# A longer lead for normalised blocks in the first layer and for gates in the recurrence

## The chip, the core and the metric

The kernel runs on one core of a Trainium2 chip. The core has five engines with queues of their own: TensorE (PE in the profile; its weight loads are PEld), VectorE (DVE), ScalarE (ACT), GpSimd (POOL) and SyncE (SP). They meet only at semaphores, and each engine takes its instructions in the order in which they are written. The metric is the device time of one launch, in microseconds. Before the change it is 1776.26 us, the median of three runs from 1769.29 to 1785.31.

## What is computed

The reference is a small language model's tower over 32 x 256 token numbers, with 128 channels, all in fp32. Cut to what this case needs:

```python
h = emb[x] + pos
x1, x2 = h, 0
for l in range(2):                                # LSH attention and a feed-forward part
    y1 = x1 + lsh_attention(layer_norm(x2), ...)
    y2 = x2 + gelu(layer_norm(y1) @ W1 + b1) @ W2 + b2
    x1, x2 = y1, y2
h = (x1 + x2) / 2
# the recurrence, per batch row over 256 positions
xn = layernorm(layernorm(h)) * gamma + beta
k, v = split(xn @ W_gh)
state[t] = sigmoid(-k[t]) * state[t-1] + sigmoid(k[t]) * g(v[t])   # the reference does it in logarithms
h = h + state + layernorm(h)
# a mixture of eight experts, top two, with a capacity
h = h + experts(layernorm(h))
```

In layer 0, x2 is zero, so its attention comes down to a constant row, and the kernel's first layer is the embedding, the position, one feed-forward part and statistics.

## The kernel before

8192 tokens are 64 tiles of 128; four tiles are a block of 512 tokens, and there are 16 blocks. x1 and x2 stay in SBUF. The program is a row of stages (first layer, attention, feed-forward of layer 1, recurrence, routing, experts), each written by hand for every engine, with a barrier between them. The change touches the first layer and the recurrence.

**First layer.** GpSimd gathers the rows of the embedding, one indirect DMA for each tile (L386), eight tiles a group. VectorE does for each group of two blocks group(g): add the position (L398), statistics of the eight tiles (L402) and seven small operations, the last of them at L415. ScalarE takes the square root (sqrt(g), L518), VectorE its reciprocal (root(g), L421). norm(i) normalises block i into one of two buffers f_xh (L428) and waits until turn(i-2) has read the buffer. TensorE turns the block (turn, L476, into one of two banks), ScalarE moves it out (evac, L522, f_lt), TensorE computes four hidden chunks (hidden, L484), ScalarE the gelus (L530), TensorE the output (output, L493), and VectorE adds the bias and takes statistics (residual, L435 and L440). The orders of the engines are:

- TensorE, body i: hidden(i+1), turn(i+2), output(i). output(i) waits for the gelus of block i, and for residual(i-2), since the output has two banks.
- VectorE, body i: norm(i+2), residual(i), then for even i group(i/2+2), and for odd i root((i-1)/2+2).
- ScalarE, body i: gelus(i+1), for odd i sqrt((i-1)/2+2), then evac(i+2). Square root and gelu each need their table loaded (1.28 us).

**Recurrence.** ScalarE normalises block i into one of two buffers re_xh (norm, L1394). TensorE turns it (turn, L1339, one bank); ScalarE moves it to one of NL = 3 buffers re_lt (evac, L1402). TensorE computes the two gate products (gates, L1347, two banks for each of two blocks); ScalarE makes four gate rows out of them (sigmoids, L1410, two buffers re_gate). VectorE does mix(i): two element operations (L1277, L1280) and two scans over 256 positions (L1284). TensorE turns the states back (back, L1356) and computes logit parts of the block from re_state and re_lt (logits, L1366). VectorE does residual(i): add (L1291), copy the logit parts (L1293), statistics (L1297). GpSimd meanwhile does two operations on x2 for every block, as soon as norm has read it (L1330). SP stores each finished block. The orders are:

- TensorE, body i: gates(i+1), turn(i+2), back(i), logits(i). gates(j) waits for the sigmoids of block j-2, turn(j) for evac(j-1), logits(i) for the copy in residual(i-1).
- ScalarE, body i: evac(i+2), sigmoids(i+1), norm(i+4). sigmoids(j) waits for mix(j-2), evac(j) for logits(j-3).
- VectorE: mix(0), then mix(i), residual(i-1) for i = 1 to 15, then residual(15).

Of the kernel before, what the change touches and what calls it, by code (L numbers as in the profile page):

```python
# [7 lines left out]
ALU = mybir.AluOpType  # L8
# [6 lines left out]
P = 128  # L15
# [10 lines left out]
BLK = 512  # L26
NBLK = T // BLK
# [61 lines left out]
def build(nc, a, out):  # L89
    with ExitStack() as ctx:  # L90
# [252 lines left out]
        def first_layer():  # L343

            with ExitStack() as ph:
# [7 lines left out]
                NGR = NT // GG  # L353
# [13 lines left out]
                with nc.Block() as block:  # L367
# [24 lines left out]
                    def _(dve):  # L392
# [25 lines left out]
                        def root(g):  # L418
                            w = slice(g * GG, (g + 1) * GG)
                            dve.wait_ge(s_rt, g + 1)  # L420
                            nc.vector.reciprocal(rstd[:, w], rstd[:, w]).then_inc(s_rs, 1)  # L421
                            dve.wait_ge(s_rs, g + 1)
# [36 lines left out]
                        norm(1)  # L459
                        group(1)  # L460
                        root(1)
                        for i in range(NBLK):
                            if i + 2 < NBLK:
                                norm(i + 2)
                            residual(i)
                            if i % 2 == 0 and i // 2 + 2 < NGR:
                                group(i // 2 + 2)
                            if i % 2 == 1 and i // 2 + 2 < NGR:
                                root(i // 2 + 2)

                    @block.tensor
                    def _(pe):
# [767 lines left out]
        def recurrence():  # L1240
            with ExitStack() as ph:
                def psb(name, shape, dt=F32):
                    return sb("re_" + name, shape, dt, ph)
# [1 line left out]
                def psem(name):  # L1245
                    return sem("re_" + name, ph)

                NL = 3
                xh, lt = psb("xh", [P, 2, BLK]), psb("lt", [P, NL, BLK])
                wgh, wgs = psb("wgh", [P, 2 * P]), psb("wgs", [P, 2 * P])  # L1250
                bias = psb("bias", [P, 3])
                rr = psb("rr", [P, 4, NT])
                gate = psb("gate", [P, 2, 4, BLK])
                g_, st = psb("g", [P, 2, BLK]), psb("state", [P, 2, BLK])
                s_w, s_f, s_b, s_bc, s_rr = (psem(n) for n in ("weights", "factors", "biases", "bias_columns", "summed"))
                s_xh, s_tp, s_lt, s_gh, s_sig, s_st, s_bk, s_c, s_h, s_lg, s_lo = (
# [5 lines left out]
                with nc.Block() as block:  # L1262
# [9 lines left out]
                    @block.vector  # L1272
                    def _(dve):
                        def mix(i):
                            u = i % 2
                            dve.wait_ge(s_sig, (i + 1) * NSIG)
                            nc.vector.scalar_tensor_tensor(out=g_[:, u], in0=gate[:, u, 2, :], scalar=0.5,  # L1277
                                                           in1=gate[:, u, 3, :], op0=ALU.min, op1=ALU.add).then_inc(s_c, 1)
                            dve.wait_ge(s_c, 2 * i + 1)
                            nc.vector.tensor_tensor(g_[:, u], g_[:, u], gate[:, u, 0, :], ALU.mult).then_inc(s_c, 1)  # L1280
                            dve.wait_ge(s_c, 2 * i + 2)
                            for t in range(2):
                                w = slice(t * S, (t + 1) * S)
                                nc.vector.tensor_tensor_scan(st[:, u, w], gate[:, u, 1, w], g_[:, u, w], 0.0, ALU.mult, ALU.add)\  # L1284
                                    .then_inc(s_st, 1)

                        def residual(i):
                            dve.wait_ge(s_h, i * 2 + 2)
                            dve.wait_ge(s_bk, i + 1)
                            x2b = x2[:, i * BLK:(i + 1) * BLK]  # L1290
                            nc.vector.tensor_tensor(x2b, ps[:, Y0 + i % 2, :], x2b, ALU.add).then_inc(s_rr, 1)  # L1291
                            dve.wait_ge(s_lg, i + 1)
                            nc.vector.tensor_copy(parts[:, i * 4:(i + 1) * 4, :],  # L1293
                                                  ps[:, LOG, 0:8 * E].rearrange("p (t x) -> p t x", t=4)).then_inc(s_lo, 1)
                            dve.wait_ge(s_rr, i + 1)
                            for t in range(i * 4, i * 4 + 4):
                                nc.vector.bn_stats(stats[:, t, :], x2[:, t * P:(t + 1) * P])  # L1297

                        link = Chain(dve, s_f)
                        link(nc.vector.tensor_tensor(rr[:, 0, :], rstd[:], gru_r[:], ALU.mult))  # L1300
                        link(nc.vector.scalar_tensor_tensor(out=rr[:, 2, :], in0=mean[:], scalar=-1.0, in1=rstd[:],
                                                            op0=ALU.mult, op1=ALU.mult))
                        link(nc.vector.tensor_tensor(rr[:, 3, :], rr[:, 2, :], gru_r[:], ALU.mult))
                        link(nc.vector.tensor_scalar(rr[:, 1, :], rstd[:], 1.0, None, ALU.add))
                        dve.wait_ge(s_w, 32)
                        link(nc.vector.tensor_scalar(wgs[:], wgh[:], lncol[:, 6:7], None, ALU.mult))
                        dve.wait_ge(s_b, 1)
                        nc.vector.tensor_copy(bias[:, 0:2], ps[:, LOG, 0:2])
                        nc.vector.tensor_scalar(bias[:, 2:3], ps[:, LOG, 0:1], -1.0, None, ALU.mult).then_inc(s_bc, 1)
                        nc.vector.tensor_copy(gw_sum[:], ps[:, LOG, E:2 * E]).then_inc(s_bc, 1)  # L1310
                        link(nc.vector.reciprocal(xh_share[:], rr[:, 0, :]))
                        link(nc.vector.tensor_tensor(xh_share[:], xh_share[:], rr[:, 1, :], ALU.mult))
                        nc.vector.tensor_copy(old_mean[:], mean[:])
                        mix(0)
                        for i in range(1, NBLK):
                            mix(i)
                            residual(i - 1)
                        residual(NBLK - 1)
# [14 lines left out]
                    def _(pe):  # L1333
# [41 lines left out]
                        pe.wait_ge(s_f, 5)  # L1375
                        gates(0)
                        turn(1)
                        for i in range(NBLK):
                            if i + 1 < NBLK:
                                gates(i + 1)  # L1380
                            if i + 2 < NBLK:
                                turn(i + 2)
                            back(i)
                            logits(i)

                    @block.scalar
                    def _(act):
                        nc.scalar.preload_act_table(ACT.Sigmoid)

                        def norm(i):  # L1390
                            if i >= 2:
                                act.wait_ge(s_tp, i - 1)
                            for t in range(i * 4, i * 4 + 4):
                                ins = nc.scalar.activation(xh[:, i % 2, t % 4 * P:(t % 4 + 1) * P], x2[:, t * P:(t + 1) * P],  # L1394
                                                           ACT.Identity, scale=rr[:, 0, t:t + 1], bias=rr[:, 3, t:t + 1])
                            ins.then_inc(s_xh, 1)

                        def evac(i):
                            act.wait_ge(s_tp, i + 1)
                            if i >= NL:  # L1400
                                act.wait_ge(s_lg, i - NL + 1)
                            nc.scalar.activation(lt[:, i % NL, :], ps[:, TURN, :], ACT.Identity).then_inc(s_lt, 1)  # L1402

                        def sigmoids(i):
                            act.wait_ge(s_gh, i + 1)
                            if i >= 2:
                                act.wait_ge(s_st, 2 * (i - 1))
                            for c, (bank, scale, f, b) in enumerate(((0, 1.0, ACT.Sigmoid, 0), (0, -1.0, ACT.Sigmoid, 2),
                                                                     (1, 1.0, ACT.Sigmoid, 1), (1, 1.0, ACT.Relu, 1))):
                                nc.scalar.activation(gate[:, i % 2, c, :], ps[:, G0 + 2 * (i % 2) + bank, :], f,  # L1410
                                                     scale=scale, bias=bias[:, b:b + 1]).then_inc(s_sig, 1)

                        act.wait_ge(s_f, 3)
                        norm(0)
                        norm(1)
                        evac(0)
                        norm(2)
                        evac(1)
                        norm(3)
                        act.wait_ge(s_bc, 2)  # L1420
                        sigmoids(0)
                        for i in range(NBLK - 1):
                            if i + 2 < NBLK:
                                evac(i + 2)
                            sigmoids(i + 1)
                            if i + 4 < NBLK:
                                norm(i + 4)

        recurrence()
        rstd_phase(LN_EPS)  # L1430
# [570 lines left out]
```

## Time and profile before

| | |
|---|---|
| median of three runs | 1776.26 us (1769.29 to 1785.31) |
| the profiled execution | 1780.27 us, its span 1778.2 us |
| granted TensorE clock over the span | 0.802 of 2.4 GHz |
| TensorE busy | 1239.0 us, 70% |
| VectorE busy | 1090.6 us, 61% |
| ScalarE busy | 707.7 us, 40% |
| GpSimd busy | 420.8 us, 24% |
| first layer | from the start to about 182 us |
| recurrence | about 1258 to 1384 us |

Busy shares over the whole span average over stages with different limits, so they say little here. The views to read are those of one stage: the busy time by stretch, who waited for whom, and the instructions in order of time. An entry such as "[3.51 <-DVE f_xh L428]" in the last of these says that the engine had stood idle for 3.51 us, and what ended it. Names such as f_xh and re_gate are the buffers named above; ps is PSUM; x stands for x1 or x2.

### The profile page before, as it was taken

The page shows a single profiled execution, that of the slowest core. Times are in us where ns is not written, and L with a number is a line of the kernel's source. Part 1 is how long each engine was busy: PE and PEld are TensorE (multiplying, and loading weights), DVE is VectorE, ACT ScalarE, POOL GpSimd, SP SyncE. Part 2 cuts the span into 40 slices and gives each one's busy share as a digit, 9 for nine tenths or more (in the row PEclk, how much of TensorE's full clock was granted, in tenths as well). Part 3 has the DMA queues.
Part 4 walks back from the last instruction along what each step waited for, and adds up shares of the span by engine and source line. Part 5 has one row for each costly group of instructions (what it writes and reads, how often), then busy time and mean ns, then how long its engine had stood idle before and what let it go on. Part 6 is the DMA issues. An engine that isn't in the chain of part 4 may idle for free. (4 is left out here: it accounts for less than half of the span.)

```text
span 1778.2 us, 27163 instructions
## 1 busy us (share of the span) xinstructions
PE 1239.0 (70%) x10371; PEld 912.9 (51%) x10371; DVE 1090.6 (61%) x2362; ACT 707.7 (40%) x1109; POOL 420.8 (24%) x412
## 2 busy tenths in 40 slices
PE   4789355867769586785867847799688232777774
PEld 2566244645546455463655524467466221666664
DVE  3543565877777777777687754443477757655531
ACT  3444333454534445343454412444565440223221
POOL 7700000000000000000000000750232701588887
PEclk9989756888968779787787857899777555898898
DMA  5400000000000000000000000000011302233332
GB/s 78 52 1 1 6 1 1 1 1 1 1 2 1 1 1 1 2 1 1 1 1 1 2 1 1 12 0 0 9 36 42 98 10 55 40 56 61 60 56 35
DMA packets 52348, 32.62 MB, mean 18 GB/s; under 512 B 15616, under 2 KB 48384, under 8 KB 52224
## 3 DMA queue, kind: packets, MB, share of 16 engines
q0 software_dynamic: 16128, 15.02, 6.7%
q1 hardware_dynamic: 36096, 15.89, 3.3%
q8 instruction: 84, 1.38, 0.3%
q14 instruction: 40, 0.33, 0.1%
HBM read 17.00 MB, written 13.89 MB: 17 GB/s over the span
## 5 line engine op out<-in xcount | busy, mean ns | idle before, releaser
L1205 POOL CAST at_cp<-at_cn 128x128 f32<-128x128 bf16 x64 | 16.8, 296 | 962.7 <-DVE at_cn L740 760.1
L747 DVE TENSOR_TENSOR at_ee<-ps,at_ee 128x1024 f32<-128x1024 f32 x128 | 150.8, 1219 | 66.6 <-PE ps L946 64.6
L1103 ACT ACTIVATE at_ee<-ps 128x2048 f32<-128x2048 f32 x64 | 120.1, 1877 | 76.4 <-PE ps L899 76.1
L1953 ACT ACTIVATE ex_ht<-ps,ex_bs 128x256 f32<-128x256 f32 x160 | 66.8, 470 | 204.6 <-PE ps L1904 198.8
L1782 POOL DMA_INDIRECT out_dram<-ex_yw,gather_i x80 | 127.9, 1599 | 39.6 <-issue 22.2
L946 PE MATMUL ps<-at_wm,at_ctm 32*128 32x256 f32 x1024 | 108.5, 434 | 30.4 <-DVE at_wm L760 17.1
L899 PE MATMUL ps<-at_qf,at_kf 32*128 32x256 f32 x1024 | 88.7, 466 | 41.1 <-ACT at_ee L1103 26.1
L1767 POOL DMA_INDIRECT ex_xg<-expert_rows,gather_i x80 | 80.2, 1002 | 99.7 <-DVE gather_i L1817 75.6
L920 PE MATMUL ps<-at_ee,at_cp 128*32 128x256 f32 x1024 | 98.5, 550 | 5.2 <-ACT at_mt L1127 5.2
L946 PEld LDWEIGHTS ps<-at_wm,at_ctm 32*128 32x128 f32 x1024 | 71.6, 204 | 58.2 <-DVE at_ee L747 27.1
L674 DVE TENSOR_REDUCE at_hi<-ps 128x64 f32<-128x2048 f32 x32 | 73.3, 2291 | 42.3 <-PE ps L863 42.3
L1904 PE MATMUL ps<-ex_xt,ex_we 128*128 128x256 f32 x320 | 89.2, 428 | 0.0
L1108 ACT ACTIVATE at_hits_t<-ps 128x2048 bf16<-128x2048 bf16 x32 | 60.1, 1877 | 67.3 <-PE ps L875 67.3
L899 PEld LDWEIGHTS ps<-at_qf,at_kf 32*128 32x128 f32 x1024 | 60.1, 223 | 51.7 <-ACT at_ee L1103 29.1
L1917 PE MATMUL ps<-ex_we,ex_ht 128*128 128x128 f32 x640 | 85.3, 291 | 0.0
L1917 PEld LDWEIGHTS ps<-ex_we,ex_ht 128*128 128x128 f32 x640 | 82.6, 209 | 0.1
L1822 DVE COPY ex_xt<-ps 128x256 f32<-128x256 f32 x40 | 17.0, 424 | 102.9 <-PE ps L1892 102.9
L956 PE MATMUL ps<-at_ee,at_vp 128*32 128x256 f32 x1024 | 72.9, 412 | 1.5 <-DVE at_ee L747 1.5
L688 DVE TENSOR_TENSOR at_lt<-ps,at_lo 128x2048 bf16<-128x2048 f32 x32 | 73.0, 2281 | 0.1
L1330 POOL TENSOR_TENSOR x<-x,re_rr 128x512 f32<-128x512 f32 x32 | 39.9, 1248 | 140.0 <-ACT re_xh L1394 138.7
L675 DVE TENSOR_REDUCE at_lo<-ps 128x64 f32<-128x2048 f32 x32 | 72.9, 2279 | 0.0
L1808 DVE TENSOR_TENSOR ex_one_hot<-ps,list_lo 128x2048 bf16<-128x2048 f32 x32 | 72.7, 2282 | 0.3
(295 smaller groups left out, 2828.1 us busy)
## 6 DMA issues: line engine op xcount, KB each, us to landing
out_dram<-x SPq DMA_DIRECT2D x16, 256.0 KB, 2.3
expert_rows<-ro_xh SPq DMA_DIRECT2D x16, 256.0 KB, 2.4
ex_we<-in_ew_dram SPq DMA_DIRECT2D x16, 256.0 KB, 3.5
ex_xg<-expert_rows,gather_i POOLq DMA_INDIRECT x80, 2.5
out_dram<-ex_yw,gather_i POOLq DMA_INDIRECT x80, 3.3
x<-in_emb_dram,f_ids POOLq DMA_INDIRECT x64, 3.7
f_w<-in_W_dram SPq DMA_DIRECT2D x4, 256.0 KB, 3.2
const<-in_consts_dram SPq DMA_DIRECT2D x1, 567.5 KB, 3.8
```

The costliest lines, as they stand in the source:

```text
L674: nc.vector.tensor_reduce(hi[:], rot, AX.X, ALU.max)
L675: link(nc.vector.tensor_reduce(lo_[:], rot, AX.X, ALU.min))
L688: nc.vector.tensor_tensor(hits, rot, lo_[:].unsqueeze(2).broadcast_to((P, 2 * XR, NK)), ALU.is_equal).then_inc(s_hit, 1)
L747: nc.vector.tensor_tensor(e2, ps[:, j:j + 2, :].rearrange("p b w -> p (b w)"), e2, ALU.mult)\
L899: ins = nc.tensor.matmul(ps[:, 4 + j, e * S:(e + 1) * S], kf[32 * j:32 * j + 32, v, e, b * S + t * P:b * S + (t + 1) * P], qf[32 * j:32 * ...
L920: ins = nc.tensor.matmul(d_ps[32 * j:32 * j + 32, :], cp[:, b % 2, t, h, :], ee[:, b % 2, t, h, :], start=(i == 0), stop=(i == 3))
L946: ins = nc.tensor.matmul(ps[:, j, e * S:(e + 1) * S], ctm[32 * j:32 * j + 32, e, t * P:(t + 1) * P], wm[32 * j:32 * j + 32, :], start=True ...
L1103: nc.scalar.activation(ee[:, b % 2, t, :, :].rearrange("p h w -> p (h w)"), ps[:, 4:8, :].rearrange("p b w -> p (b w)"), ACT.Exp).then_inc ...
L1767: nc.gpsimd.indirect_dma_start(out=xg[:, n % NBUF, t, :], out_offset=None, in_=rows_dram, in_offset=bass.IndirectOffsetOnAxis(ap=gather_i[ ...
L1782: nc.gpsimd.indirect_dma_start(out=out_rows, in_=yw[:, m % NBUF, t, :], in_offset=None, out_offset=bass.IndirectOffsetOnAxis(ap=gather_i[: ...
L1904: ins = nc.tensor.matmul(ps[:, 2 + pair % 3, c % 2 * S:(c % 2 + 1) * S], we1[:, e % 2, c * P:(c + 1) * P], xt[:, n % 2, :], start=True, st ...
L1917: ins = nc.tensor.matmul(ps[:, 6 + n % 2, t * P:(t + 1) * P], ht[:, n % 2, c, t * P:(t + 1) * P], we2[:, e % 2, c, :], start=(c == 0), sto ...
```

## The change

In the first layer VectorE's order is altered: norm(2) goes ahead of the loop, body i has norm(i+3) in the place of norm(i+2), and root stands first in an odd body, ahead of norm and residual. The other engines' orders there are as before.

In the recurrence TensorE's body i is gates(i+2), turn(i+3), back(i), logits(i), with gates(1) and turn(2) ahead of the loop. ScalarE's body i is evac(i+3), sigmoids(i+2), norm(i+5), with evac(2), norm(4), sigmoids(1) ahead of it. re_lt has four buffers in place of three, and re_gate three (NGATE) in place of two; sigmoids(j) now waits for mix(j-3). PSUM banks are shared out as before.

```diff
@@ first layer, VectorE
                         root(1)
+                        norm(2)
                         for i in range(NBLK):
-                            if i + 2 < NBLK:
-                                norm(i + 2)
+                            if i % 2 == 1 and i // 2 + 2 < NGR:
+                                root(i // 2 + 2)
+                            if i + 3 < NBLK:
+                                norm(i + 3)
                             residual(i)
                             if i % 2 == 0 and i // 2 + 2 < NGR:
                                 group(i // 2 + 2)
-                            if i % 2 == 1 and i // 2 + 2 < NGR:
-                                root(i // 2 + 2)
@@ recurrence, buffers
-                NL = 3
+                NL, NGATE = 4, 3
...
-                gate = psb("gate", [P, 2, 4, BLK])
+                gate = psb("gate", [P, NGATE, 4, BLK])
@@ recurrence, TensorE
                         gates(0)
                         turn(1)
+                        gates(1)
+                        turn(2)
                         for i in range(NBLK):
-                            if i + 1 < NBLK:
-                                gates(i + 1)
                             if i + 2 < NBLK:
-                                turn(i + 2)
+                                gates(i + 2)
+                            if i + 3 < NBLK:
+                                turn(i + 3)
                             back(i)
                             logits(i)
@@ recurrence, ScalarE
                         def sigmoids(i):
                             act.wait_ge(s_gh, i + 1)
-                            if i >= 2:
-                                act.wait_ge(s_st, 2 * (i - 1))
+                            if i >= NGATE:
+                                act.wait_ge(s_st, 2 * (i - NGATE + 1))
...
                         sigmoids(0)
-                        for i in range(NBLK - 1):
-                            if i + 2 < NBLK:
-                                evac(i + 2)
-                            sigmoids(i + 1)
-                            if i + 4 < NBLK:
-                                norm(i + 4)
+                        evac(2)
+                        norm(4)
+                        sigmoids(1)
+                        for i in range(NBLK - 2):
+                            if i + 3 < NBLK:
+                                evac(i + 3)
+                            sigmoids(i + 2)
+                            if i + 5 < NBLK:
+                                norm(i + 5)
```

VectorE in the first layer, from the end of group(2) on, before the change: norm(3), residual(1), root(2), norm(4), residual(2).

```order
L415 TENSOR_SCALAR tmp<-tmp 128x8
L428 TENSOR_SCALAR f_xh<-x,mean,rstd 128x128 x4
L435 TENSOR_TENSOR x<-ps,b2r 128x512
L440 BN_STATS stats<-x 128x6 x4
L421 RECIPROCAL rstd<-rstd 128x8
L428 TENSOR_SCALAR f_xh<-x,mean,rstd 128x128 x4
L435 TENSOR_TENSOR x<-ps,b2r 128x512
L440 BN_STATS stats<-x 128x6 x4
```

The same place with the change: root(2), norm(4), residual(1), norm(5), residual(2).

```order
L415 TENSOR_SCALAR tmp<-tmp 128x8
L421 RECIPROCAL rstd<-rstd 128x8
L428 TENSOR_SCALAR f_xh<-x,mean,rstd 128x128 x4
L435 TENSOR_TENSOR x<-ps,b2r 128x512
L440 BN_STATS stats<-x 128x6 x4
L428 TENSOR_SCALAR f_xh<-x,mean,rstd 128x128 x4
L435 TENSOR_TENSOR x<-ps,b2r 128x512
L440 BN_STATS stats<-x 128x6 x4
```

norm(3) no longer stands behind group(2); it stands ahead of residual(0) now, and root(2) has moved up to the end of the group.

TensorE at the start of the recurrence before: turn(0), gates(0), turn(1), gates(1), turn(2), back(0), and the first of the logits.

```order
L1339 MATMUL ps<-const,re_xh 128x128 x4
L1347 MATMUL ps<-re_lt,re_wgs 128x512 x2
L1339 MATMUL ps<-const,re_xh 128x128 x4
L1347 MATMUL ps<-re_lt,re_wgs 128x512 x2
L1339 MATMUL ps<-const,re_xh 128x128 x4
L1356 MATMUL ps<-const,re_state 128x128 x4
L1366 MATMUL ps<-gate_w,re_state 128x8
```

The same place with the change (its lines are one higher).

```order
L1340 MATMUL ps<-const,re_xh 128x128 x4
L1348 MATMUL ps<-re_lt,re_wgs 128x512 x2
L1340 MATMUL ps<-const,re_xh 128x128 x4
L1348 MATMUL ps<-re_lt,re_wgs 128x512 x2
L1340 MATMUL ps<-const,re_xh 128x128 x4
L1348 MATMUL ps<-re_lt,re_wgs 128x512 x2
L1340 MATMUL ps<-const,re_xh 128x128 x4
L1357 MATMUL ps<-const,re_state 128x128 x4
L1367 MATMUL ps<-gate_w,re_state 128x8
```

gates(2) and turn(3) have come in ahead of back(0), and so on for every later block.

## Rows read from the trace of the kernel before

**Rows 1.** Busy time by stretch: start:end, length, busy of each engine, clock, DMA

```profile
core 0: us, PE busy (x) PEld busy (x) DVE busy (x) ACT busy (x) POOL busy (x), PEclk, DMA share, GB/s
142.63:155.43 12.80, 9.29 (x46) 7.03 (x45) 6.54 (x25) 5.02 (x7) 0.00 (x0) 0.87 0.00 0
155.43:162.88 7.45, 7.45 (x46) 5.49 (x45) 2.78 (x10) 4.57 (x6) 0.00 (x0) 1.00 0.01 2
1268.46:1382.00 113.54, 95.42 (x430) 69.25 (x430) 77.51 (x155) 64.88 (x130) 33.72 (x26) 0.76 0.12 35
1275.05:1283.63 8.58, 8.58 (x28) 6.41 (x29) 5.04 (x10) 1.50 (x4) 2.71 (x2) 0.50 0.12 32
1298.34:1302.28 3.94, 3.94 (x27) 2.94 (x25) 0.77 (x2) 3.74 (x8) 0.00 (x0) 1.00 0.03 8
```

**Rows 2.** Waits in the first layer, 41 to 163 us: total, times, longest

```profile
PE ps L476 <- DVE f_xh L428: 21.2, 6, 3.6
```

**Rows 3.** First layer in order of time: start, length, instruction, idle time before it

```profile
142.63 3.60 PE L484 MATMUL ps<-f_lt,f_w 128*128 128x512 f32 x8
149.74 0.66 PE L476 MATMUL ps<-const,f_xh 128*128 128x128 f32 x4 [3.51 <-DVE f_xh L428]
...
142.83 0.69 DVE L435 TENSOR_TENSOR x<-ps,b2r 128x512 f32<-128x512 f32 x1 [4.59 <-PE ps L493]
148.57 1.11 DVE L428 TENSOR_SCALAR f_xh<-x,mean,rstd 128x128 f32<-128x128 f32 x4
...
148.70 0.21 ACT L518 ACTIVATE rstd<-tmp 128x8 f32<-128x8 f32 x1 [0.44 <-DVE tmp L415]
150.43 0.78 ACT L522 ACTIVATE f_lt<-ps,lncol 128x512 f32<-128x512 f32 x1 [1.53 <-PE ps L476]
...
41.28 3.60 PE L484 MATMUL ps<-f_lt,f_w 128*128 128x512 f32 x8
...
47.55 0.21 ACT L518 ACTIVATE rstd<-tmp 128x8 f32<-128x8 f32 x1 [0.64 <-DVE tmp L415]
```

**Rows 4.** TensorE in the recurrence, in order of time

```profile
1275.05 1.12 PE L1356 MATMUL ps<-const,re_state 128*128 128x128 f32 x4 [4.17 <-DVE re_state L1284]
...
1283.63 0.80 PE L1356 MATMUL ps<-const,re_state 128*128 128x128 f32 x4
...
1298.34 0.60 PE L1356 MATMUL ps<-const,re_state 128*128 128x128 f32 x4
...
1302.28 0.60 PE L1339 MATMUL ps<-const,re_xh 128*128 128x128 f32 x4
...
1379.28 1.11 PE L1356 MATMUL ps<-const,re_state 128*128 128x128 f32 x4
```

**Rows 5.** Waits in the recurrence, 1268 to 1385 us

```profile
DVE re_g L1277 <- ACT re_gate L1410: 37.5, 8, 7.5
...
PE ps L1356 <- DVE re_state L1284: 17.8, 8, 4.2
```

**Rows 6.** The gathers: the last one issued, and the time to landing of all

```profile
85.94 0.94 POOL L386 DMA_INDIRECT x<-in_emb_dram,f_ids  x1 [0.30 <-issue]
...
DMA to landing us min/median/max: 3.2/3.7/4.9
```

**Rows 7.** VectorE's bodies in the recurrence, and the lengths of GpSimd's operations

```profile
1349.40 0.67 DVE L1277 SCALAR_TENSOR_TENSOR re_g<-re_gate 128x512 f32<-128x512 f32 x1
...
1354.35 0.86 DVE L1297 BATCH_NORM_STATS2 stats<-x 128x6 f32<-128x128 f32 x4
...
1376.51 0.67 DVE L1277 SCALAR_TENSOR_TENSOR re_g<-re_gate 128x512 f32<-128x512 f32 x1
...
1380.63 0.67 DVE L1291 TENSOR_TENSOR x<-ps,x 128x512 f32<-128x512 f32 x1
...
L1330 POOL TENSOR_TENSOR x<-x,re_rr x32: 1037/1301/1412, 1261.6 to 1362.3; 128x512 f32<-128x512 f32 x32
```

**Rows 8.** ScalarE in the recurrence, in order of time

```profile
1268.30 1.64 ACT L1394 ACTIVATE re_xh<-x,re_rr 128x128 f32<-128x128 f32 x4
...
1272.59 2.44 ACT L1410 ACTIVATE re_gate<-ps,re_bias 128x512 f32<-128x512 f32 x4
```

More of the change, by code:

```diff
@@ L1274, in mix @@
                         def mix(i):
-                            u = i % 2
+                            u, v = i % 2, i % NGATE
                             dve.wait_ge(s_sig, (i + 1) * NSIG)
-                            nc.vector.scalar_tensor_tensor(out=g_[:, u], in0=gate[:, u, 2, :], scalar=0.5,
-                                                           in1=gate[:, u, 3, :], op0=ALU.min, op1=ALU.add).then_inc(s_c, 1)
+                            nc.vector.scalar_tensor_tensor(out=g_[:, u], in0=gate[:, v, 2, :], scalar=0.5,
+                                                           in1=gate[:, v, 3, :], op0=ALU.min, op1=ALU.add).then_inc(s_c, 1)
                             dve.wait_ge(s_c, 2 * i + 1)
-                            nc.vector.tensor_tensor(g_[:, u], g_[:, u], gate[:, u, 0, :], ALU.mult).then_inc(s_c, 1)
+                            nc.vector.tensor_tensor(g_[:, u], g_[:, u], gate[:, v, 0, :], ALU.mult).then_inc(s_c, 1)
                             dve.wait_ge(s_c, 2 * i + 2)
@@ L1283, in mix @@
                                 w = slice(t * S, (t + 1) * S)
-                                nc.vector.tensor_tensor_scan(st[:, u, w], gate[:, u, 1, w], g_[:, u, w], 0.0, ALU.mult, ALU.add)\
+                                nc.vector.tensor_tensor_scan(st[:, u, w], gate[:, v, 1, w], g_[:, u, w], 0.0, ALU.mult, ALU.add)\
                                     .then_inc(s_st, 1)
@@ L1405, in sigmoids @@
                             act.wait_ge(s_gh, i + 1)
-                            if i >= 2:
-                                act.wait_ge(s_st, 2 * (i - 1))
+                            if i >= NGATE:
+                                act.wait_ge(s_st, 2 * (i - NGATE + 1))
                             for c, (bank, scale, f, b) in enumerate(((0, 1.0, ACT.Sigmoid, 0), (0, -1.0, ACT.Sigmoid, 2),
                                                                      (1, 1.0, ACT.Sigmoid, 1), (1, 1.0, ACT.Relu, 1))):
-                                nc.scalar.activation(gate[:, i % 2, c, :], ps[:, G0 + 2 * (i % 2) + bank, :], f,
+                                nc.scalar.activation(gate[:, i % NGATE, c, :], ps[:, G0 + 2 * (i % 2) + bank, :], f,
                                                      scale=scale, bias=bias[:, b:b + 1]).then_inc(s_sig, 1)
```

## The prediction, made before the changed kernel was run

> **What bounds the kernel now.** I first took the two stages that the diff touches and looked for the engine that they wait for. Block i names 512 tokens; a body is what TensorE does between one block's output and the next.
>
> *First layer.* The busy times by stretch [rows 1] show two kinds of body for the same work of TensorE (46 fp32 matmuls start in each): one of 7.45 us, in which TensorE is busy all the time at a granted clock of 1.00 (2.4 GHz), and one of 12.80 us, in which it is busy 9.29 us. The waits [rows 2] give the cause: six times TensorE stood 3.5 us before the turn (L476), until VectorE had written the normalised block (L428), 21.2 us in all. The rows in order of time [rows 3] show why VectorE was late: at 142.83 it begins the residual of block 2k, goes through the whole of group(k+2), and writes the normalised block 2k+3 only from 148.57 to 149.7. TensorE reached that turn at 146.2 and gets to it at 149.74. Of the 5.35 us by which this body is longer, 3.51 are that wait; the other 1.84 are the output behind it, run partly at 1.2 GHz, since the granted clock of the body is 0.87 against 1.00 [rows 1, 3]. There are six, one for each of group(2) to group(7).
>
> *Recurrence.* Blocks follow each other at (1379.28 - 1275.05) / 15 = 6.95 us, from back(0) to back(15) [rows 4]. TensorE waits 17.8 us in eight waits for VectorE's states before back (L1356), of which 4.2 are the first of them, and VectorE waits for ScalarE's gates (L1277), 37.5 us in eight [rows 5]. The chain is gates, sigmoids, mix, back: with one block of lead for the gates, every second block runs through it in series. The granted clock is 0.76 over the loop [rows 1], so 0.24 / 0.5 = 48% of it ran at 1.2 GHz. A body all at 1.2 GHz without a wait took 1283.63 - 1275.05 = 8.58 us; at 2.4 GHz back, logits and gates took 1302.28 - 1298.34 = 3.94 and the turn 0.60, together 4.5 [rows 1, 4].
>
> **The change in the first layer.** No instruction is added or removed. norm(i+3) now stands ahead of residual(i), so block 2k+3 is normalised before group(k+2) begins. It needs turn(2k+1) done (two buffers), which is a body old by then. Its 1.1 us [rows 3] lie in the time in which VectorE waits for the output, so they cost nothing; without that cover they would cost 1.1 us a block.
>
> What is late next? ScalarE does gelus(2k+2), sqrt(k+2), evac(2k+3) in this order. The sqrt waits for the end of group(k+2); it started 148.70 - 142.63 = 6.07 us after hidden(2k+2) started, and 47.55 - 41.28 = 6.27 us in the first such body, when the gathers still ran [rows 3]. It takes 0.21 and the evac behind it 0.78, so the turned rows are there 7.1 to 7.3 us after the start of hidden(2k+2). TensorE comes to hidden(2k+3) at 7.45. It fits by 0.15 to 0.35 us; I take the wait as 0 and keep 0.3 a body (1.8 us in all) for the range.
>
> root(k+2) is now ahead of residual(2k+1) and waits there for the same sqrt. Queued behind it on VectorE are norm(2k+4) and residual(2k+1). The root can run at about 6.4 us, the norm until 7.7, and the output that the residual waits for ends at 7.45 (its row starts 0.2 us later, 142.83 against 142.63). So the residual comes some 0.1 us late, and TensorE asks for it only in output(2k+3), a body later: nothing. The gathers, POOL's queue, are no bound: the last starts at 85.94 and none lands more than 4.9 us after it starts [rows 6], and group(7), the last to need them, would come five pairs of short bodies after the first, at about 41.3 + 5 x 14.9 = 116.
>
> So each long body becomes one of 7.45: **6 x (12.80 - 7.45) = 32.1 us less**. The time at full clock is part of this, and the rows bear it out: the body without a wait has 1.00 all through [rows 1].
>
> **The change in the recurrence.** Again no work is added. The gates of block i+2 stand ahead of back(i), with a third buffer for the sigmoids and a fourth for the turned rows. The wait before back for a late sigmoid goes: sigmoids(i+1) is then done about a body before mix(i+1) wants it. SP's stores of the rows still follow the residual, and POOL's two operations follow the norm, which runs one block further ahead than mix needs.
>
> What bounds it next? TensorE needs 4.5 us a body at 2.4 GHz and 8.58 at 1.2. VectorE needs 4.12 us for a mix and a residual when POOL is idle (1376.51 to 1380.63), and 1355.21 - 1349.40 = 5.81 when both of POOL's operations run beside it [rows 7]; the rest lie between. I take 5.3, nearer to the second, since POOL works for every block in the middle of the stage. ScalarE needs four sigmoids (2.44) and four norms (1.64) [rows 8] and one evac, less than 5. So at 2.4 GHz VectorE is the bound with 5.3 a body, and at 1.2 GHz TensorE with 8.58.
>
> The open size is the clock. It stands at 0.50 in the body behind the wait of 4.17 us before back(0) [rows 1, 4], and was lowered in the first layer behind 3.51 us; such waits go. But TensorE will still idle about 5.3 - 4.5 = 0.8 us a body where VectorE is the bound. Bounds: 48% of the time at 1.2 GHz as now gives 1 / (0.52/5.3 + 0.48/8.58) = 6.49 us a body; none gives 5.3. I take 40%, close to the present share, since waits remain in every fast body: 1 / (0.60/5.3 + 0.40/8.58) = 6.25. **15 x (6.95 - 6.25) = 10.5, say 10 us less**; bounds 15 x 0.46 = 7 and 15 x 1.65 = 25.
>
> At the start norm(4) now stands ahead of sigmoids(1): mix(1) gets its gates 1.64 us later [rows 8]. back(1) came at 1283.63 behind slow logits and gates without waiting for VectorE, so this hides; uncovered it costs 1.6.
>
> **Sum.** The profiled execution took 1780.3 us (span 1778.2), 4.0 above the median of the runs, 1776.3. Less 42 it is 1738.3, and as a median 1734.3. I write 1734.
>
> **A rule against it.** VectorE's mix and residual took 5.81 us beside POOL against 4.12 alone, 1.7 us more, and one POOL operation takes at least 1.04 [rows 7]. The Trainium skill (SBUF — State Buffer, "SBUF: two separate sides") says that VectorE's operations with two SBUF inputs and GpSimd's hold a shared port as an exclusive lock, not as a share of bandwidth. Worked out from the rows as a mechanism: if both POOL operations of a block held VectorE up for all their length, a body of VectorE would be 4.12 + 2 x 1.04 = 6.2 us, and the mean at 40% slow 1 / (0.60/6.2 + 0.40/8.58) = 6.97, no gain at all. By the row of 5.81 it would be 6.6, by my 5.3 it is 6.25. This is rival 2.
>
> **Rivals.**
> 1. *The clock holds in the recurrence.* With no long wait left TensorE stays at 2.4 GHz and VectorE sets 5.3 a body: 32 + 25 = 57 less, 1719. For it: the first layer's bodies without a wait stay at 1.00. Against it: those have no idle time, this loop has 0.8 us a body, and its logits are many short matmuls.
> 2. *VectorE and POOL take turns, or the slow share grows.* The recurrence gains nothing: 32 less, 1744.
> 3. *The first layer's wait moves to hidden(2k+3).* The turned rows now come behind the sqrt with 0.15 to 0.35 us to spare. If group, sqrt and evac together take 3.0 us longer than now, 0.3 of it free, half the gain is gone: 16 + 10 = 26 less, 1750. Against it: the two sqrt rows, 100 us apart, agree to 0.2 us.
> 4. *Slower.* The same place, deciding the sign: TensorE at hidden(2k+3), held by the chain residual, group, sqrt, evac. It gives even time when that chain ends 42 / 6 = 7.0 us after TensorE asks, that is 14.5 us after hidden(2k+2) starts instead of 7.3; at 8 us the kernel takes 1776 + 6 = 1782. Only a gather that is still missing at group(k+2) could do that, and the last of them lands before 92 us, 24 us ahead of group(7).
>
> **Chances.** The forecast 0.55, rival 1 0.13, rival 2 0.20, rival 3 0.09, rival 4 0.03. The range 1714 to 1752 reaches from rival 1 less a few us for the spread of the runs (1769 to 1785) to rival 3, and leaves out the rest. A change of 1%, 17.8 us, is about what a measurement tells from none: faster by more 0.93, within it 0.05, slower by more 0.02.
>
> **What would show it.** Right: no wait of TensorE for L428's successor between the first turn and the stage's end, every body of the first layer 7.4 to 7.5 us, clock 1.00 there, stage shorter by 32. In the recurrence no wait of VectorE for the sigmoids after the first blocks, back to back 5.3 to 8.6 us, mean near 6.25, clock near 0.8. Wrong in the first layer: TensorE waits at hidden for the turned rows. Wrong in the recurrence: a clock above 0.9 (rival 1), or VectorE busy throughout at 6.2 us a body (rival 2).

## The result, and the profile with the change

The changed kernel takes 1705.51 us, the median of four runs (1704.07 to 1709.47), beside 1773.65 for the kernel before in the same comparison; the ratio is 0.961, 95% interval 0.956 to 0.966. Forecast were 1734, range 1714 to 1752: the sign was right, the gain of 42 us was too small by 26, and the range missed. The profiled execution has a span of 1702.2 us beside 1778.2.

The first view is the busy time by stretch of the changed kernel, with the columns of [rows 1]: two bodies of the first layer, then whole stages, cut where the statistics behind the first layer begin, where the attention and where the recurrence begin, and where the statistics behind the recurrence begin.

```profile
core 0: us, PE busy (x) PEld busy (x) DVE busy (x) ACT busy (x) POOL busy (x), PEclk, DMA share, GB/s
85.16:92.60 7.44, 7.44 (x46) 5.48 (x45) 6.62 (x26) 4.91 (x7) 0.08 (x1) 1.00 0.26 20
92.60:100.05 7.45, 7.45 (x47) 5.49 (x46) 2.78 (x10) 4.57 (x6) 0.00 (x0) 1.00 0.00 0
0.00:150.00 150.00, 123.17 (x708) 89.82 (x708) 77.77 (x288) 75.96 (x105) 62.41 (x68) 1.00 0.47 39
153.30:1215.50 1062.20, 773.42 (x7600) 549.65 (x7600) 717.81 (x1471) 447.41 (x590) 74.14 (x112) 0.81 0.01 2
1215.50:1308.60 93.10, 84.36 (x454) 61.91 (x454) 77.42 (x171) 72.09 (x146) 35.26 (x32) 0.87 0.16 48
1308.60:1702.20 393.60, 221.77 (x1609) 188.50 (x1609) 210.57 (x426) 110.52 (x269) 242.79 (x200) 0.76 0.28 52
```

The same stages of the kernel before:

```profile
0.00:183.00 183.00, 135.43 (x708) 99.45 (x708) 77.45 (x287) 76.53 (x105) 64.17 (x68) 0.94 0.25 32
186.40:1258.50 1072.10, 783.18 (x7600) 554.63 (x7600) 718.13 (x1471) 447.17 (x590) 74.12 (x112) 0.80 0.01 2
1258.50:1385.00 126.50, 103.38 (x454) 74.52 (x454) 82.01 (x172) 72.17 (x146) 39.86 (x32) 0.74 0.12 35
1385.00:1778.20 393.20, 217.03 (x1609) 184.27 (x1609) 210.77 (x426) 110.32 (x269) 242.68 (x200) 0.77 0.29 52
```

The first layer lost 33.0 us and the recurrence 126.5 - 93.1 = 33.4. The body with a group (the first row above) now takes 7.44 us like its neighbour, at a clock of 1.00. The stages in between, the same code in both, took 9.9 us less in these two profiles; the last stages are equal. 33.0 + 33.4 = 66.4 agrees with the difference of the medians, 68.1; what the 9.9 us are, e5 tells.

How near the first layer came to its next wait is seen in order of time, on ScalarE and TensorE (compare [rows 3]):

```profile
85.16 3.60 PE L485 MATMUL ps<-f_lt,f_w 128*128 128x512 f32 x8
...
91.22 0.21 ACT L519 ACTIVATE rstd<-tmp 128x8 f32<-128x8 f32 x1 [0.45 <-DVE tmp L415]
91.34 0.76 ACT L523 ACTIVATE f_lt<-ps,lncol 128x512 f32<-128x512 f32 x1
...
92.60 3.60 PE L485 MATMUL ps<-f_lt,f_w 128*128 128x512 f32 x8
```

The sqrt started 6.06 us after hidden, the evac behind it ended at 92.10, and the next hidden started at 92.60: 0.5 us to spare.

In the recurrence the waits of 37.5 and 17.8 us of [rows 5] have become these. VectorE's two are ahead of mix(0) and mix(1); TensorE's one is ahead of back(14), near the end of the loop:

```profile
DVE re_g L1278 <- ACT re_gate L1413: 9.1, 2, 7.5
...
PE ps L1357 <- DVE re_state L1285: 1.5, 1, 1.5
```

From mix(1) on VectorE is busy without a gap. The first operation of three mixes running, and back(15) on TensorE, which answers to the last row of [rows 4] (back(0) was at 1233.24):

```profile
1257.87 1.51 DVE L1278 SCALAR_TENSOR_TENSOR re_g<-re_gate 128x512 f32<-128x512 f32 x1
...
1262.82 1.34 DVE L1278 SCALAR_TENSOR_TENSOR re_g<-re_gate 128x512 f32<-128x512 f32 x1
...
1267.60 1.09 DVE L1278 SCALAR_TENSOR_TENSOR re_g<-re_gate 128x512 f32<-128x512 f32 x1
```

```profile
1302.98 1.09 PE L1357 MATMUL ps<-const,re_state 128*128 128x128 f32 x4
```

Those bodies take 4.95 and 4.78 us; nine of them, from 1243.51 to 1286.39, take 4.76 on the mean. Back to back it is (1302.98 - 1233.24) / 15 = 4.65 us, where before it was 6.95. The granted clock between the two backs, and over the middle of the loop:

```profile
1233.24:1303.00 69.76, 67.83 (x402) 50.93 (x401) 68.37 (x145) 57.13 (x114) 25.20 (x23) 0.94 0.19 54
1245.00:1278.00 33.00, 32.53 (x194) 23.21 (x193) 32.55 (x70) 30.96 (x65) 14.96 (x15) 1.00 0.19 55
```

So what went beyond the forecast lies in the recurrence: 33 us where 10 were forecast.

### The profile page after: what moved, and what is told of

It reads as the page before. It is cut to its first block and busy times, and to the rows that moved or that the text cites. A ratio compares the mean times of both kernels' runs of the same rounds, so it can differ in the third digit from the quotient of the medians.

```text
span 1702.2 us, 27161 instructions
## 1 busy us (share of the span) xinstructions
PE 1202.7 (71%) x10371; PEld 889.9 (52%) x10371; DVE 1085.7 (64%) x2362; ACT 707.4 (42%) x1109; POOL 414.6 (24%) x412
## 5 line engine op out<-in xcount | busy, mean ns | idle before, releaser
L921 PE MATMUL ps<-at_ee,at_cp 128*32 128x256 f32 x1024 | 94.3, 531 | 5.2 <-ACT at_mt L1128 5.2
L1910 PEld LDWEIGHTS ps<-ex_xt,ex_we 128*128 128x128 f32 x320 | 66.2, 218 | 9.3
```

The costliest lines, as they stand in the source:

```text
L921: ins = nc.tensor.matmul(d_ps[32 * j:32 * j + 32, :], cp[:, b % 2, t, h, :], ee[:, b % 2, t, h, :], start=(i == 0), stop=(i == 3))
L1910: ins = nc.tensor.matmul(ps[:, 2 + pair % 3, c % 2 * S:(c % 2 + 1) * S], we1[:, e % 2, c * P:(c + 1) * P], xt[:, n % 2, :], start=True, st ...
```

## The experiments

Stage times below are spans between the same instructions as above ("stage" is the recurrence); they tell more than the kernel's time, since the stages in between vary. Each is read from one profile. Where the code of the recurrence was the same, it took 93.1 us three times (the changed kernel, e5, e10), and 126.5 and 129.1 with the old orders (the kernel before, e1).

**Each part alone, e1 and e2.** e1 is the first hunk of the diff on the kernel before, e2 all the others.

> Only the first layer's order is changed; the recurrence is that of before. Theory (two parts that add up): the first layer ends at 150.0 us instead of 183.0, the recurrence keeps its 126.5 us (start of its factors to start of the statistics behind it), and the kernel is 33 us faster than before, ratio 0.981. The stages between (1072.1 us before, 1062.2 with the change, same code) stay within the spread of the runs. Rival (the shift in time or the first layer itself makes the stages between 10 us faster): 43 us faster, and those stages again near 1062.

Measured: 1746.88 us against 1776.84, ratio 0.981 (0.977 to 0.985). First layer 150.9 us, stage 129.1, the stages between (from the end of the first layer) 1072.6.

> Only the recurrence is changed. Theory: its stage falls from 126.5 to about 93 us, the first layer stays at 183, and the kernel is 33 us faster, ratio 0.981; with the other part alone that adds up to the whole. Rival (the two parts share their gain, for instance by the stages between): 43 us or more.

Measured: 1751.55 us, ratio 0.985 (0.981 to 0.988). First layer 182.7 us, stage 94.1, between 1082.1.

By stage the parts are independent and add up, 32 to 33 us each. By the kernel's time they give 30 and 25. The stages between, which neither edit touches, took 1072.6 and 1082.1 us here and 1075.5 in the kernel before, cut at the same points, so the 2 and 7 us that are missing are within what these stages vary by.

**The changed kernel again, e5,** for those stages. No edit.

> The changed kernel once more, for a second profile of it. The stages between the first layer and the recurrence, whose code no kernel here alters, took 1065.5, 1072.3, 1072.3, 1072.6, 1075.5 and 1082.1 us in six profiles. Theory A (they vary from run to run by their clock): this profile need not give 1065.5 again, but something between 1065 and 1082. Theory B (the change makes them faster): 1065.5 again within 1 us. First layer 150, recurrence 93.1 in both cases.

Measured: 1708.05 us against 1776.08. First layer 150.1, between 1076.0, stage 93.1. So the stages between took 1065.5 and 1076.0 us in two profiles of one kernel: theory A. Their granted clock was 0.81 and 0.80, and with the same matmuls TensorE was busy 773 and 784 us. The 10 us between the first two profiles are no effect of the change. With 1062.2 in the expectation of e1 and 1065.5 here the same profile is meant, cut 3.3 us later or earlier.

**GpSimd beside the scans, e3.**

```diff
                             pool.wait_ge(s_xh, i + 1)
+                            if i >= 3:
+                                pool.wait_ge(s_c, 2 * (i - 3) + 2)
```

> The changed kernel, but GpSimd's two operations on block i of the recurrence wait until the second element operation of mix(i-3) is done, so that they run beside the scans, as they did before the change. Theory A (the change also moved GpSimd's work away from the scans, and that is part of its gain): scans go from 0.68 back to about 1.04 us, VectorE's body from 4.8 to 5.3 to 5.8 us, the stage from 93 to 101 to 108 us, 8 to 15 us slower than the changed kernel. Theory B (where GpSimd's operations fall does not matter, VectorE loses the same somewhere): VectorE's body stays at 4.8, no difference beyond 2 us.

Measured: 1711.84 us, stage 93.8. The edit did what it should: GpSimd's pair starts with the scans in every body. VectorE's scans in the first fence, GpSimd's pair in the second:

```profile
1270.77 2.07 DVE L1285 TENSOR_TENSOR_SCAN re_state<-re_gate,re_g 128x256 f32<-128x256 f32 x2
...
1275.68 2.07 DVE L1285 TENSOR_TENSOR_SCAN re_state<-re_gate,re_g 128x256 f32<-128x256 f32 x2
```

```profile
1270.88 2.80 POOL L1333 TENSOR_TENSOR x<-x,re_rr 128x512 f32<-128x512 f32 x2 [2.12 <-DVE re_g L1281]
```

The body is 4.91 us, 0.15 more than in the changed kernel. The scans pay 0.8 us (2.07 against 1.27), the element operations, which had paid 0.4 to 0.8, pay nothing. Theory B: for the stage as a whole it hardly matters where GpSimd falls, though single bodies of the changed kernel run from 4.35 to 5.57 us by it. It also prices my 5.3: a body with the scans beside GpSimd is 4.9.

**The wait filled in the kernel before, e4.** The long-wait bodies get work for TensorE, and keep their wait.

```diff
                                 turn(i + 2)
+                            if i % 2 == 0:
+                                if i >= 2:
+                                    pe.wait_ge(s_rr, i - 1)
+                                for _k in range(4):
+                                    nc.tensor.matmul(ps[:, Y0 + i % 2, 0:256], ident, const[:, 0:256],
+                                                     start=True, stop=True)
                             back(i)
```

> The kernel before with four more fp32 matmuls of 128x256, whose results nobody reads, ahead of back(i) for even i of the recurrence, where TensorE stood waiting for 2 us. All waits for the sigmoids stay. Theory A (most of the recurrence's gain is the clock, which the short wait loses): granted clock of the stage from 0.74 to 0.95 or more, two bodies 11 us instead of 13.9, the stage some 20 us shorter, kernel at 1753. Theory B (the clock is lowered by the logits' short matmuls and not by the wait): clock stays near 0.74 to 0.8, the filler costs up to 8 x 1.7 = 14 us, kernel 1775 to 1790. Should the gain be less than 10 us with the clock at 1.00, the chain through gates, sigmoids, mix and back binds, and the lead is the larger part.

Measured: 1765.51 us, ratio 0.993 (0.990 to 0.996).

```profile
1256.20:1368.40 112.20, 100.45 (x518) 72.51 (x518) 80.59 (x172) 72.20 (x146) 40.52 (x32) 0.88 0.14 39
```

Clock 0.88 for 0.74, stage 112.2 for 126.5. More work for TensorE makes the stage 14.3 us shorter (the medians differ by 11.3): neither theory's number, but the clock counts, and it does not explain all. VectorE still waits 0.6 to 1.9 us for the sigmoids in most bodies, after 4.2 and 2.5 in two early ones, and these waits the lead removes.

**The wait put back in the changed kernel, e6, and filled there, e9.** e9 has the four matmuls of e4 ahead of the same wait.

```diff
                                 turn(i + 3)
+                            if i % 2 == 0:
+                                pe.wait_ge(s_c, 2 * i + 3)
                             back(i)
```

> The changed kernel, but in every second body of the recurrence TensorE waits ahead of back(i) until the first element operation of mix(i+1) is done: some 2.6 us of idle time in every second body, as before the change, with all leads and buffers kept. At 2.4 GHz this costs VectorE nothing: back and logits are done 0.5 us before it asks for them. Theory A (the clock is lost by such a wait): granted clock of the stage falls from 0.87 towards 0.74, VectorE starts to wait for the logits, the stage goes from 93 to 105 us or more. Theory B (the clock does not hang on these waits): stage 93 to 95 us, clock 0.85 or more.

> As e6, with the same wait in every second body, but TensorE computes four fp32 matmuls of 128x256 that nobody reads (1.7 us at 2.4 GHz) ahead of it, so that it stands only some 0.9 us. When back(i) may start is the same as in e6. Theory A (e6 was slower, 107.3 against 93.1 us, because the clock fell): clock of the stage 0.87 again, stage 93 to 96 us. Theory B (e6 was slower because back(i) came late): stage near 107 us again, whatever the clock.

Measured: e6 1726.11 us, ratio 0.971 (0.967 to 0.976); e9 1715.85 us, ratio 0.964 (0.959 to 0.970). The stage of e6, then that of e9:

```profile
1221.90:1329.20 107.30, 91.94 (x454) 67.89 (x454) 81.38 (x171) 71.91 (x146) 38.02 (x32) 0.79 0.14 41
```

```profile
1219.80:1316.80 97.00, 90.08 (x518) 68.88 (x518) 81.44 (x171) 71.97 (x146) 38.38 (x32) 0.94 0.16 46
```

TensorE's waits in e6:

```profile
PE ps L1357 <- DVE re_g L1278: 8.4, 5, 1.9
```

It stood at five of the eight places, between 1.1 and 1.9 us; in e9 it stood at none. With the wait the clock of the stage is 0.79 and it takes 107.3 us; with the same wait and an engine that works through most of it 0.94 and 97.0. back(i) may start at the same point in both. So of the 14.2 us that the wait costs, 10.3 are the clock, and 3.9 are left for the late back and the filler.

**Which buffer carries it, e7 and e12.** One number each: NGATE = 2 in e7, NL = 3 in e12.

> The changed kernel with two gate buffers in place of three (sigmoids(j) waits for mix(j-2) again), all orders kept. Theory A (the lead of TensorE's gates alone does it, ScalarE has time): sigmoids(i+2) starts as mix(i) ends and needs 2.4 us, VectorE spends 1.85 of them in residual(i-1) and then has gates(i+1) ready anyway; stage 93 to 95 us. Theory B (the third buffer carries the gain): VectorE waits for ScalarE again, stage above 100 us.

> The changed kernel with three buffers of turned rows in place of four: evac(i+3) has to wait for logits(i), which reads the same buffer. ScalarE then gets the turned rows of block i+3, and behind them the sigmoids of block i+2, only after logits(i). Theory A (the fourth buffer is needed): VectorE waits for the sigmoids or TensorE for the turned rows, the clock falls, stage above 97 us. Theory B (logits(i) is done before evac(i+3) has to be, the leads hide it): stage 93 to 94.

Measured: e7 1712.86 us with a stage of 93.2, e12 1734.20 us with

```profile
1215.50:1334.90 119.40, 102.51 (x454) 69.99 (x454) 79.07 (x171) 72.37 (x146) 40.63 (x32) 0.73 0.13 37
```

The third gate buffer does nothing for the stage (the runs of e7, 1709.66 to 1715.84 us, overlap those of e5, 1706.73 to 1714.37). Without the fourth buffer of turned rows the stage loses 26.3 of its 33.4 us again. The cause is in e12's waits: evac(i+3) is held by logits(i), behind it the sigmoids, and on TensorE gates(i+3).

```profile
ACT re_lt L1405 <- PE ps L1367: 34.0, 13, 3.9
DVE re_g L1278 <- ACT re_gate L1413: 33.2, 15, 7.5
...
PE ps L1348 <- ACT re_lt L1405: 12.3, 15, 1.9
```

The gates of two bodies running in e12:

```profile
1264.68 3.54 PE L1348 MATMUL ps<-re_lt,re_wgs 128*128 128x512 f32 x4 [0.75 <-ACT re_lt L1405]
...
1271.66 3.68 PE L1348 MATMUL ps<-re_lt,re_wgs 128*128 128x512 f32 x4 [0.75 <-ACT re_lt L1405]
```

TensorE stands only 0.75 us in this body of 6.98 us, but the gates behind the wait take 3.54 and 3.68 us, where they took 1.96 in the changed kernel. Of the 26.3 us, 18.1 are longer busy time of TensorE (102.51 against 84.36) for the same instructions, at a clock of 0.73 against 0.87. So the waits need not be 2 us long for the clock to be low.

**The first layer's room, e10.** Eight more statistics for each group into a tile of their own.

> The changed kernel with eight more statistics in each group of the first layer, 1.65 us, written to a tile that nobody reads. In the changed kernel's trace the evac behind the sqrt ended 6.94 us after hidden(2k+2) started and hidden(2k+3) starts at 7.44, so 0.4 to 0.5 us are to spare. Theory A (the sqrt is next in line and the spare time is that small): TensorE waits 1.2 us for the turned rows at hidden(2k+3) in six bodies, first layer 150 to 157 us, 7 us slower. Theory B (there is more room than that, VectorE waits 4.8 us per output anyway): first layer stays at 150 to 152.

Measured: 1715.48 us, first layer 159.5, 9.5 more. The wait stands where it was looked for:

```profile
PE ps L488 <- ACT f_lt L526: 5.7, 6, 0.9
```

A body with a group took 99.57 - 91.02 = 8.55 us (start of hidden to start of hidden), 1.1 more than 7.45, which makes 6.6 of the 9.5. Of the rest 2.2 lie before the first such body, where group(0) and group(1) stand ahead of it, and 0.6 in the neighbours, which took 7.55 us. Theory A, though the whole is more than the 7 us expected: 0.5 us of room, and every microsecond behind it counts six times.

**Two attempts to beat the changed kernel, e8 and e11.** e8 puts sigmoids(1) ahead of norm(4); e11 adds to it, in GpSimd's loop, `if i >= 4: pool.wait_ge(s_st, 2 * (i - 4) + 2)`.

> The changed kernel with sigmoids(1) ahead of norm(4) at the start of the recurrence, as before the change. In the changed kernel VectorE waited 1.59 us for sigmoids(1), behind norm(4) of 1.65 us. Theory A (VectorE is the bound from the first mix on): 1.5 us less in the stage, 91.6. Theory B (my price of nothing was right, TensorE at 1.2 GHz hides it there): 93.1 again. The kernel's time can hardly tell 1.5 us; the stage in the trace does.

> The changed kernel with sigmoids(1) ahead of norm(4), and with GpSimd's two operations on block i waiting for the states of block i-4, so that they run beside residual, which reads only one operand from SBUF per operation, and not beside the element operations (1.1 to 1.5 us in the changed kernel, 0.69 alone). Theory A (VectorE's 4.77 us a body is the bound and 0.65 of it is GpSimd's doing): VectorE's body 4.2 to 4.4, TensorE the bound with 4.5, stage 93 to 90 us. Theory B (GpSimd costs VectorE the same wherever it stands, as in e3): 93 us again.

Measured: e8 1709.70 us, stage 93.3; e11 1714.21 us, stage 94.5. Neither gains. In e8 mix(1) comes 1.5 us earlier behind mix(0) (2.80 us instead of 4.32), but the next bodies fall into another phase with GpSimd and take 4.93, 5.64 and 5.56 us, where the changed kernel's took 4.35, 5.56 and 5.05: 1.2 of the 1.5 us are given back within three blocks, and from mix(0) to mix(15) it is 70.96 us against 70.91. In e11 only 4 of GpSimd's 14 waits were for the states, 9.4 us; the rest were still for the norm. Where GpSimd did wait for the states, its pair took 2.16 us and the residual beside it 1.5, so all four times it ran into the next mix, whose first operation took 1.44 us for 0.67, and the body 4.88. The bodies beside GpSimd were 4.8 to 5.6 us, and one of 4.2 to 4.4 was not reached. The changed kernel remains the fastest that was run; e8 (1706.16 to 1712.22) cannot be told from e5 (1706.73 to 1714.37).

## Why the prediction was wrong, step by step

- **First layer, 32.1 us less.** Right: 33.0. No wait for the norm in the loop, both kinds of body 7.44 to 7.45 us, clock 1.00. The next in line was named rightly (sqrt and evac ahead of hidden), and its room, 0.15 to 0.35 us in the forecast, is 0.5; e10 shows that it is that small.
- **Recurrence, the mechanism.** Right: the waits for the sigmoids go, VectorE becomes the bound, with TensorE close behind. The two parts add up (e1, e2).
- **Recurrence, the size: the step that failed.** Forecast: 15 x (6.95 - 6.25) = 10 us. Measured: 15 x (6.95 - 4.65) = 34.5, of which 1.1 go at the start, where back(0) comes later. Three terms of that sum were mis-sized. They are put into the forecast's own formula one after the other:
  - *"I take 5.3"* for VectorE's body at 2.4 GHz. It is 4.76. I leaned on the row of 5.81, which is one of the longest bodies; the same trace has one of 4.93 (1286.82 to 1291.75), and with scans fully beside GpSimd it is 4.91 (e3). This gives 5.79 for 6.25, 7 us.
  - *"I take 40%, close to the present share, since waits remain in every fast body."* The granted clock between the backs is 0.94, so 12% ran at 1.2 GHz. Waits did remain, but only a few tenths of a microsecond a body, and with them the clock was 1.00 over the middle of the loop, with TensorE busy 32.53 of 33.00 us. Waits of 1.1 to 1.9 us lowered it, as e6 and e9 show by putting them in and filling them, and in e12 0.75 us once a body went with 0.73. This gives 5.03 for 5.79, 11 us, the largest of the three.
  - *The mean over fast and slow time itself.* It charges 8.58 us for each slow body, as if nothing were queued ahead. A short slow stretch is hidden by the lead: at 1278.24 the gates took 3.43 us for 1.96, and VectorE's bodies went on at 4.78 and 4.53. (TensorE had not stood for longer than in the bodies before it; why the clock fell there, no run shows.) That is the way from 5.03 to 4.65, 6 us.
- **The bounds.** Those of the recurrence, 7 and 25 us, did not hold 33. The lower body time of 4.12, which the profile showed for VectorE alone, belonged in the range; it and TensorE's 4.5 would have given 15 x (6.95 - 4.5) = 37.
- **Rival 1 (the clock holds)** was the nearer one, given 0.13, and was itself too slow by the same 5.3. **Rival 2** fell: VectorE and GpSimd do hold each other up, but in e3 2.80 us of GpSimd's work cost VectorE 0.8, not its whole length. The Trainium skill (SBUF — State Buffer, "SBUF: two separate sides") speaks of an exclusive lock. The trace of e3 agrees only in part: the scans and GpSimd's pair, 1.27 and 2.16 us alone, were both done in 2.91 us (1270.77 to 1273.68), where one behind the other would take 3.43. The 6.2 us body that I built on it counted every operation of GpSimd against VectorE, also those that run beside the statistics and the copy. (By the row of 5.81 the forecast's formula gives 6.7, not 6.6.) **Rivals 3 and 4** needed 3 us and 7 us more on the chain to hidden; it came 0.5 us early.
- **Prices of nothing.** norm(4) ahead of sigmoids(1): it costs nothing, as forecast, but for another reason: VectorE did wait 1.59 us for mix(1), and without that wait its next bodies are longer beside GpSimd and take the time back (e8). The gathers and the residual behind root cost nothing either.
- **The third gate buffer** was described as part of what lets the wait go. It has no part in it (e7). The fourth buffer of turned rows, named beside it, has the larger one (e12).

## What to carry to other kernels

Where TensorE stands for some 2 us in every second body, or for 0.75 us in every body as in e12, taking the wait away can be worth far more than the wait: TensorE's waits of 17.8 us were part of a gain of 33. Price such a change from both ends by the bare time of a body of each engine, alone and at 2.4 GHz, rather than by a mean over fast and slow stretches that holds only where nothing is queued ahead. And when a lead is lengthened, ask which buffer is read last: here it was the turned rows, held by the logits, and not the gates.

## What the runs showed that was not expected

- More work can make a stage shorter: four matmuls that nobody reads in every second body took 14.3 us off the stage of the kernel before (e4) and 10.3 off that of e6 (e9), as the granted clock rose.
- The attention and the feed-forward of layer 1, the same code in every kernel here, took from 1065.5 to 1082.1 us in fourteen profiles between the same two points. That is nearly a 1% change of the kernel, and it is why stages were compared and not only medians.
